# Attention with an MoE layer: biases as matmul terms, merged q/k and z steps, and a redistribution of vector work over ScalarE and GpSimd

**Trace summary.** The page is one execution under the profiler, slowest core; times in us unless marked ns, Lnnn a source line. Parts: engine busy times, 40 slices in busy tenths (PEclk is TensorE's granted clock), DMA queues, the critical chain, the costliest instruction groups (busy, mean ns, idle before and its releaser), DMA issues.

```text
span 2029.9 us, 37788 instructions
## 1 busy us (share of the span) xinstructions
PE 1872.9 (92%) x12842; PEld 1658.8 (82%) x12842; DVE 1188.9 (59%) x2494; ACT 688.6 (34%) x1317; POOL 360.6 (18%) x625
## 2 busy tenths in 40 slices
PE   3888888888389999999999999999999999999998
PEld 2777667676278889999999899999989999999998
DVE  3999899899377675444544444444444444444444
ACT  2667666666222222222222222222222222222222
POOL 4344444444300031100110110011001101100000
PEclk9999999899689999999999999999999999999999
DMA  4665655655100020010001001000100100000000
GB/s 91 85 92 93 82 85 89 84 86 68 52 4 0 1 83 1 0 42 1 1 0 42 2 0 41 1 1 0 42 2 0 41 1 1 0 0 11 21 21 32
DMA packets 80592, 65.91 MB, mean 32 GB/s; under 512 B 38665, under 2 KB 75633, under 8 KB 78449
## 3 DMA queue, kind: packets, MB, share of 16 engines
q1 hardware_dynamic: 80496, 64.66, 17.2%
HBM read 30.98 MB, written 8.39 MB: 19 GB/s over the span
## 4 chain that ended last, share of the span: by engine, by line
PE 70%; DVE 1%; issue 1%; ACT 0%; DVEq 0%; ACTq 0%
PE psum L1002 35%; PE psum L989 35%; DVE stage L945 0%; ACT h_raw L825 0%; DVE h_hi L891 0%; PE psum L1029 0%; PE psum L1049 0%; DVE h_lo L893 0%; DVE w_lo L865 0%; ACT w_hi L817 0%; DVE x L901 0%; PE psum L1039 0%; DVE bit L939 0%; DVE tried L941 0%; DVE accept L935 0%
## 5 line engine op out<-in xcount | busy, mean ns | idle before, releaser
L825 ACT ACTIVATE h_raw<-psum,b 128x512 f32<-128x512 f32 x512 | 351.9, 687 | 1092.6 <-PE psum L989 1092.6
L891 DVE CAST h_hi<-h_raw 128x512 fp32r<-128x512 f32 x512 | 224.4, 438 | 700.1 <-ACT h_raw L825 696.2
L1002 PE MATMUL psum<-w_hi,h_hi 128*128 128x256 f32 x2048 | 575.9, 281 | 3.9 <-issue 2.1
L1002 PE MATMUL psum<-w_hi,h_lo 128*128 128x256 f32 x2048 | 575.0, 281 | 0.0
L1002 PE MATMUL psum<-w_lo,h_hi 128*128 128x256 f32 x2048 | 574.6, 281 | 0.0
L989 PE MATMUL psum<-x2T_hi,w_hi 128*128 (+1 forms) x1024 | 409.5, 400 | 9.5 <-DVE w_lo L865 4.9
L1002 PEld LDWEIGHTS psum<-w_hi,h_hi 128*128 128x128 f32 x2048 | 384.5, 188 | 28.6 <-DVE h_lo L893 3.5
L1002 PEld LDWEIGHTS psum<-w_lo,h_hi 128*128 128x128 f32 x2048 | 390.7, 191 | 18.9
L989 PE MATMUL psum<-x2T_lo,w_hi 128*128 (+1 forms) x1024 | 405.1, 396 | 0.0
L989 PE MATMUL psum<-x2T_hi,w_lo 128*128 (+1 forms) x1024 | 399.0, 390 | 0.0
L1002 PEld LDWEIGHTS psum<-w_hi,h_lo 128*128 128x128 f32 x2048 | 384.5, 188 | 0.0
(11 more groups left out here) (140 smaller groups left out, 1456.7 us busy)
## 6 DMA issues: line engine op xcount, KB each, us to landing
q_stk<-q_hi SPq DMA_DIRECT2D x64, 128.0 KB, 4.2
k_stk<-k_hi SPq DMA_DIRECT2D x64, 128.0 KB, 5.0
stage<-in_w1T SPq DMA_DIRECT2D x8, 1024.0 KB, 4.7
stage<-in_w2T SPq DMA_DIRECT2D x8, 1024.0 KB, 6.8
x<-in_x SPq DMA_DIRECT2D x16, 256.0 KB, 2.6
ctx_raw<-in_ctxT SPq DMA_DIRECT2D x16, 256.0 KB, 3.4
k_stk<-k_lo SPq DMA_DIRECT2D x32, 128.0 KB, 5.0
q_stk<-q_lo SPq DMA_DIRECT2D x32, 128.0 KB, 5.5
```

The costliest lines, as they stand in the source:

```text
L825: act.activation(h_raw[j % 2][:], h_bank[j % HB], ACT.Gelu_apprx_tanh, bias=b1_now[s][:, j:j + 1]).then_inc(gelu_done, 1)
L891: dve.tensor_copy(h_hi[j % HN][:], h_raw[j % 2][:]).then_inc(h_hi_done, 1)
L1002: last = pe.matmul(y_bank[y][:, c, :], a[j % HN][:, tok], m[s][:, j, :], start=(j == 0 and i == 0 and c % 2 == 0), stop=(j == JC - 1 and i ...
```

**Old kernel.**

| what | value |
|---|---|
| time, median of 3 | 2037.54 us |
| profiled execution: its own time / span of its records | 2031.7 / 2029.9 us |
| attention part | about 25 to 540 us of the span |
| busy in 210 to 240 us: PE, DVE, ACT, POOL | 24.42, 27.88, 20.40, 13.57 us |
| the same in 450 to 480 us | 26.10, 27.95, 20.26, 13.73 us |
| one turn (one batch), steady part | 370 us / 12.25 = 30.2 us |
| granted TensorE clock in the attention part | 0.88 to 1.00 in 30 us stretches |

**Computes.**

```python
def xattn(encoded, decoded, Wq, bq, Wk, bk, Wv, bv, gamma, beta):
    q, k, v = decoded @ Wq.T + bq, encoded @ Wk.T + bk, encoded @ Wv.T + bv   # 16 heads of 16
    attn = softmax(einsum('bhqd,bhkd->bhqk', q, k))
    v = where(isnan(v), 0.0, v)
    x = einsum('bhqk,bhkd->bhqd', attn, v).reshape(B, Sq, D) + decoded
    return (x - mean(x)) * rsqrt(var(x) + 1e-5) * gamma + beta
x = x + xattn(ctx, layernorm(x), ...)
x = x + moe(layernorm(x), gate, w1, b1, w2, b2)      # 8 experts, hidden 1024
```

**Patch.** q and k share one tile, so that one ScalarE copy and one VectorE subtraction handle both, and five stacking DMAs take the place of six. The biases are added in PSUM by one more matmul for each group of products. v is copied out of PSUM by ScalarE. The floor of the softmax sum is replaced by a tiny bias in the copy of z. VectorE no longer aggregates the statistics: GpSimd forms the variances from them, and takes the root by `pow`. The sum of z and the residual moves from VectorE in slot (0, 7) to GpSimd, and its statistics to VectorE's slot (1, 1). SyncE issues the load of z (second half) behind the first stack and not ahead of it. `v_pos` shares the buffer of `xres`.

```diff
@@ SyncE
-            for dst, row, src in ((q_stk, 0, q_hi), (k_stk, 0, k_hi), (q_stk, 1, q_hi), (k_stk, 1, k_lo), (q_stk, 2, q_lo), (k_stk, 2, k_hi)):
-                sp.dma_start(dst[h][row * DH:(row + 1) * DH, :, :].bitcast(F32),
-                             src[:].bitcast(F32)).then_inc(stacked[h], 16)
+            sp.dma_start(qk_stk[h][0:DH, :, :, :].bitcast(F32), qk_hi[:].bitcast(F32)).then_inc(stacked[h], 16)
+            for row, i, src in ((1, 0, qk_hi), (1, 1, qk_lo), (2, 0, qk_lo), (2, 1, qk_hi)):
+                sp.dma_start(qk_stk[h][row * DH:(row + 1) * DH, :, i, :].bitcast(F32),
+                             src[:, i, :].bitcast(F32)).then_inc(stacked[h], 16)
...
             if live(2):
-                wait(sp, mv_done, b + 2)
+                wait(sp, root_done, ROOT_STEPS * (b - 1 - FIRST) + STATS_READ)
...
             if live(-1):
                 store_z(b - 1, 1)
-                load_z(b - 1, 1)
...
             if live(1):
                 stack(b + 1, 0)
+            if live(-1):
+                load_z(b - 1, 1)
+            if live(1):
                 stack(b + 1, 1)
@@ GpSimd
-    ROOT_STEPS = 15
+    ROOT_STEPS, STATS_READ = 9, 3
...
-            pool.tensor_scalar(ve[:], mv[:, :, :, 1], EPS, None, ALU.add).then_inc(root_done, 1)
...
+            pool.tensor_tensor(spread[:], stats[:, :, :, 1], stats[:, :, :, 4], ALU.subtract).then_inc(root_done, 1)
+            pool.tensor_tensor(total[:], stats[:, :, :, 1], stats[:, :, :, 4], ALU.add).then_inc(root_done, 1)
+            pool.tensor_tensor(squares[:], stats[:, :, :, 2], stats[:, :, :, 5], ALU.add).then_inc(root_done, 1)
...
+            pool.tensor_scalar(scaled[:], squares[:], 4.0 / D, 4.0 * EPS, ALU.mult, ALU.add).then_inc(root_done, 1)
...
+            pool.tensor_tensor(ve[:], scaled[:], spread2[:], ALU.add).then_inc(root_done, 1)
+            after(7)
+            pool.tensor_tensor(half_root[:], ve[:], power[:], ALU.pow).then_inc(root_done, 1)
...
+        def add_residual(p):
+            wait(pool, xres_ready, p + 1)
+            wait(pool, t_loaded, 16 * TB * (p + 1))
+            alone(pool, pool_passed)
+            pool.tensor_tensor(t[:], t[:], xres[:], ALU.add).then_inc(t_ready, 1)
...
+            if live(-1):
+                add_residual(b - 1)
@@ ScalarE
-            act.activation(q_hi[:], turn[:, 0, :], ACT.Identity, bias=bq[:, h:h + 1])
-            act.activation(k_hi[:], turn[:, 1, :], ACT.Identity, bias=bk[:, h:h + 1]).then_inc(qk_hi_ready, 1)
+            act.activation(qk_hi[:], turn, ACT.Copy).then_inc(qk_hi_ready, 1)
+
+        def keep_v(n):
+            wait(act, v_full, n + 1)
+            wait(act, v_ready, n)
+            act.activation(v_raw[:], turn, ACT.Copy).then_inc(v_raw_ready, 1)
...
+                    if at == (1, 0) and live(1):
+                        keep_v(n)
@@ VectorE
-            dve.scalar_tensor_tensor(q_lo[:], turn[:, 0, :], bq[:, h:h + 1], q_hi[:].bitcast(F32), ALU.add, ALU.subtract)
-            dve.scalar_tensor_tensor(k_lo[:], turn[:, 1, :], bk[:, h:h + 1], k_hi[:].bitcast(F32), ALU.add, ALU.subtract)\
-               .then_inc(qk_lo_ready, 1)
+            dve.tensor_tensor(qk_lo[:], turn, qk_hi[:].bitcast(F32), ALU.subtract).then_inc(qk_lo_ready, 1)
...
-            dve.tensor_scalar(z_sum[:], zz[:, :, :, DH], 1e-30, None, ALU.max).then_inc(z_sum_done, 1)
-            wait(dve, z_sum_done, unit + 1)
-            dve.reciprocal(z_inv[:], z_sum[:]).then_inc(z_inv_done, 1)
+            dve.reciprocal(z_inv[:], zz[:, :, :, DH]).then_inc(z_inv_done, 1)
...
-                    if (h, j) == (1, 0) and live(1):
-                        wait(dve, v_full, n + 1)
-                        wait(dve, v_ready, n)
-                        dve.tensor_tensor(v_raw[:], turn, bv[:], ALU.add).then_inc(v_raw_ready, 1)
...
-                    if (h, j) == (0, 7) and live(-1):
-                        add_residual(p)
+                    if (h, j) == (1, 1) and live(-1):
                         wait(dve, t_ready, p + 1)
                         statistics(b, AFTER, lambda i: t[:, i, :])
-                    if (h, j) == (0, 7) and (live(-1) or live(-2) or live(2)):
-                        means(b, live)
@@ TensorE
+            three(turn[:, 0, :], [... the six products of q ...],
+                  [(qk_bias[:], pick[:, h:h + 1].to_broadcast([4 * KC, S]))])
+            three(turn[:, 1, :], [... the six products of k ...],
+                  [(qk_bias[:], pick[:, KC + h:KC + h + 1].to_broadcast([4 * KC, S]))]).then_inc(qk_full, 1)
...
+                last = three(turn[:, i, :], [... the six products of v ...],
+                             [(one[:].to_broadcast([2, P]), v_bias[:])])
```

More of the change, by code:

```diff
@@ L36 @@
 N_LOGITS = TOKENS * E
-STACK_DMAS = 6
+STACK_DMAS = 5
+INF = float("inf")
 def wait(eng, sem, value):
@@ L74, in attention @@
     beta = sb("beta", [P, TB, D])
-    bv = sb("bv", [P, TB, D])
-    bq = sb("bq", [P, KC])
-    bk = sb("bk", [P, KC])
+    b_qk = sb("b_qk", [P, 2, KC])
+    b_parts = sb("b_parts", [P, 2, 2, KC], F32R)
+    qk_bias = sb("qk_bias", [4 * KC, P], F32R)
+    v_bias = sb("v_bias", [2, D], F32R)
+    pick = sb("pick", [4 * KC, 2 * KC], F32R)
+    one = sb("one", [2, 1], F32R)
+    tiny = sb("tiny", [P, 1])
     ctx_raw = sb("ctx_raw", [P, KC, S])
@@ L85, in attention @@
     xT_lo = sb("xT_lo", [P, KC, S], F32R)
-    q_hi, q_lo, k_hi, k_lo = (sb(n, [P, S], F32R) for n in ("q_hi", "q_lo", "k_hi", "k_lo"))
-    q_stk = [sb(f"q_stk{h}", [P, UH, S], F32R) for h in range(2)]
-    k_stk = [sb(f"k_stk{h}", [P, UH, S], F32R) for h in range(2)]
+    qk_hi, qk_lo = (sb(n, [P, 2, S], F32R) for n in ("qk_hi", "qk_lo"))
+    qk_stk = [sb(f"qk_stk{h}", [P, UH, 2, S], F32R) for h in range(2)]
     v_raw = sb("v_raw", [P, TB, D])
-    v_pos = sb("v_pos", [P, TB, D])
+    v_pos = xres
     v = sb("v", [P, TB, HEADS, VP])
@@ L99, in attention @@
     zT = sb("zT", [P, 2, S])
-    z_sum = sb("z_sum", [P, TB, UH])
     z_inv = sb("z_inv", [P, TB, UH])
@@ L111, in attention @@
     stats = sb("stats", [P, NORMS, TB, 6])
-    mv = sb("mv", [P, NORMS, TB, 2])
-    ve, neg_mu, root, root_a, root_b = (sb(n, [P, NORMS, TB]) for n in ("ve", "neg_mu", "root", "root_a", "root_b"))
+    power = sb("power", [P, NORMS, TB])
+    total, neg_total, spread, squares, scaled, spread2, ve, half_root = (sb(n, [P, NORMS, TB]) for n in (
+        "total", "neg_total", "spread", "squares", "scaled", "spread2", "ve", "half_root"))
     rstd, shift = sb("rstd", [P, NORMS, TB]), sb("shift", [P, NORMS, TB])
@@ L131, in attention @@
     z_stored = [sem(f"z_stored{h}") for h in range(2)]
+    bias_split, b_parts_set, bias_turned, bias_set, tiny_set = (sem(n) for n in (
+        "bias_split", "b_parts_set", "bias_turned", "bias_set", "tiny_set"))
     gate_set, const_set, root_done, xb_ready, x1_ready, v_pos_done, v_ready, ctx_hi_done, ctx_ready = (sem(n) for n in (
@@ L135, in attention @@
         "exp_done", "xT_hi_ready", "qk_hi_ready", "zT_ready", "xres_ready", "u_ready", "xhat2_ready", "xhat_ready", "x2T_hi_ready", "lgT_ready"))
[L136 to L139, removed]
+    w_split, max_done, probsT_ready, xT_lo_ready, qk_lo_ready, v_raw_ready, z_inv_done, z_ready = (sem(n) for n in (
+        "w_split", "max_done", "probsT_ready", "xT_lo_ready", "qk_lo_ready", "v_raw_ready", "z_inv_done", "z_ready"))
+    t_ready, stat_done, x2T_lo_ready, logits_ready = (sem(n) for n in (
+        "t_ready", "stat_done", "x2T_lo_ready", "logits_ready"))
     s_full, probsT_full, pv_full, z_full, xT_full, qk_full, v_full, x2T_full, lgT_full, lg_full = (sem(n) for n in (
@@ L170, in ahead, with stats_by @@
         return (b + 1, 0, j + by - UH) if live(1) else None
+    ROOT_STEPS, STATS_READ = 9, 3
+    def stats_by(b):
+        if isinstance(b, int):
+            return sum(min(max(b + k + 1, 0), B) for k in (2, -1, -2))
+        return 3 * b + 2
     def head(b, h, j):
@@ L186, in _ @@
         sp.dma_start(gate_raw[:, :, 0:E], io["gateT"]).then_inc(w_loaded, 16)
-        for name, dst in (("gamma", gamma), ("beta", beta), ("bv", bv), ("bq", bq), ("bk", bk)):
+        for i, name in enumerate(("bq", "bk")):
+            sp.dma_start(b_qk[:, i, :], io[name]).then_inc(b_loaded, 16)
+        sp.dma_start(u[0:2, 0, :], io["bv"][0:2, 0, :]).then_inc(b_loaded, 16)
+        for name, dst in (("gamma", gamma), ("beta", beta)):
             sp.dma_start(dst[:], io[name]).then_inc(b_loaded, 16)
@@ L246, in _ @@
         for h in range(2):
-            pool.memset(q_stk[h][:].bitcast(F32), 0.0)
-            pool.memset(k_stk[h][:].bitcast(F32), 0.0)
+            pool.memset(qk_stk[h][:].bitcast(F32), 0.0)
+        pool.memset(one[:].bitcast(F32), 1.0)
         pool.memset(v[:, :, :, DH + 1:VP], 0.0)
-        pool.memset(mv[:], 1.0)
+        pool.memset(stats[:], 1.0)
+        pool.memset(power[:], -0.5)
         pool.memset(v[:, :, :, DH:DH + 1], 1.0).then_inc(const_set, 1)
@@ L259, in after @@
                 alone(pool, pool_passed)
```

(80 more changed lines are left out.)

**After the run.** Change in run time: +3.1%.

The changed kernel takes 2098.36 us (median of 4 runs, 2096.07 to 2100.86) where the kernel before takes 2036.84 us: ratio 1.0313, 95% interval [1.0289, 1.0338]. It is slower by 61.5 us between these medians, and by 3.1%, or 64 us, by the ratio. The whole loss lies in the attention part: GpSimd's first operation of the experts' part starts at 626.09 us in this trace and at 561.12 us in the one before.

A forecast was written before the change was run, and what follows sets the result against it. VectorE was taken to set the pace in the attention part. Per turn, 2.8 us freed - 3 stalled + 1.1 idle absorbed was put at 0.9 to 1.2 us, some 17 us in all: 2020 us, range 1994 to 2044.

The forecast's parts named there:

- VectorE sets the pace and 2.8 us a turn are taken from it: Attention part: VectorE works about 27.5 of 30.2 us a turn; moved and merged work frees about 2.8 us, 43 us over 15.5 turns.
- The load is late and VectorE stalls some 3 us a turn in slot (1, 1), ahead of the statistics: Sum of z ready 8.9 us after the low parts in slot (0, 5), VectorE there after about 5.9: some 3 us lost.
- 3.5 + 4 + 1.28: From the low parts in slot (0, 5): 3.5 us issue, about 4 us landing of z, 1.28 us GpSimd sum.
- About 1.1 us of VectorE's other idle time goes into this stall: Of VectorE's 1.9 us idle a turn behind TensorE's transposes, about 1.1 us is absorbed, as TensorE runs ahead during the stall.
- The strongest way to the other side: Load of z lands after 5.6 us, TensorE's clock falls: over 4 us a turn lost, 2048 us; any slowdown over 0.2%: 0.18.
- Six bias matmuls at 0.12 us each hardly count: On TensorE, said to have room: six added matmuls a turn, about 0.12 us each from start to start, should hardly count.
- The sum costs 1.28 us on GpSimd: GpSimd's sum of z and the residual, after the load lands: 1.28 us, the last term of the 8.9 us.

**Why the prediction was wrong.**

The prediction was 2020 us, 17 us faster, and the measured time 2098.36 us is 61.5 us slower (64 us by the ratio of 1.0313) and outside the range of 1994 to 2044 us. The main cause of the outcome is that the load of z (the attention output of the batch before, second half) is issued behind the five DMAs of the first stack of q and k. With that one order put back, and all else of the change kept, the kernel took 2045.58 us, ratio 1.0061 in place of 1.0313: 51 of the 64 us. With that order alone changed in the kernel before, it took 2108.98 us (one run) beside 2033.04.

Point by point:

- **VectorE sets the pace and 2.8 us a turn are taken from it.** The direction holds: in a turn that took 30.2 us before and takes 35.2 us now, it was busy for 27.6 us and is for 25.4 us. That is 2.2 us, not 2.8. It then stopped being the limit. (In the sum of 2.8 us the aggregation with its wait stood at 0.67 us; its row gives (6.1 + 2.8) / 12.25 = 0.73.)
- **The load is late and VectorE stalls some 3 us a turn in slot (1, 1), ahead of the statistics.** It stalled 33.4 us in 10.5 turns, 3.2 us. That the number fits is luck: both sides of that difference were 2 us too short and cancelled. In one turn of the trace it was 11.1 us from the end of the low parts of q and k to the sum, not 8.9 (the prediction's own terms, 3.5 + 4 + 1.28, make 8.8), since the load took 6.1 us to land and not 4; and VectorE came there after 7.9 us, not 5.9; 1.4 us of that it waited for TensorE on the way (in the same turn). The Trainium skill, "DMA: Bandwidth & Descriptors", section "Queues, rings and completion order", says that each DMA engine takes the descriptors of a ring in their order; the traces agree, with 2.0 us for the load ahead of a stack and 6.1 us for the one behind it.
- **About 1.1 us of VectorE's other idle time goes into this stall, "since TensorE runs ahead meanwhile".** This is the step that failed. VectorE's idle time behind TensorE did not shrink, it grew from 2.0 us to (45.9 + 23.4) / 10.5 = 6.6 us a turn. The prediction followed the late sum as far as VectorE and stopped there. The statistics of that sum feed the chain of roots on GpSimd, and its result is due on ScalarE three slots later. In one turn of the trace the chain took 4.0 us; ScalarE waited 3.0 us for it, TensorE 3.9 us behind ScalarE and then worked at 1.2 GHz for 5 us, VectorE waited 2.4 and 2.9 us behind TensorE. Where the load was put ahead and the statistics also went back from slot (1, 1) to (0, 7), another 34 us came back, and the kernel took 2013.42 us, ratio 0.9892: the rest of the change then is a gain of 22 us. Not all of the 6.6 us is this chain: in that kernel VectorE still waited (52.8 + 0.5) / 12.4 = 4.3 us a turn for TensorE. Moved alone, with the load still late, the statistics would only have waited earlier; that was not tried.
- **The strongest way to the other side**, a later landing with TensorE at the lower clock, over 4 us a turn, 2048 us, was seen, and both of its conditions came true, a landing after 6.1 us (it had 5.6) and a granted clock of 0.50. It was sized by the first wait alone. The real loss was 35.2 - 30.2 = 5.0 us a turn net of all that was freed.
- **Six bias matmuls at 0.12 us each hardly count.** Wrong in size. With 8 or 2 rows between matmuls of 128 rows, from start to start each took 0.21 us before and 0.30 us after it, 0.5 us in all or 3 us a turn. Leaving them out gave 12 us with the load late (ratio 1.0313 to 1.0252) and 16 us with it ahead (1.0061 to 0.9983). The Trainium skill, "TensorEngine Tiling (Array Packing)", section "Tiling Modes", says that a change of the tiling mode drains TensorE; that fits the traces, in which the same matmuls padded to 128 rows stood 0.12 us apart, though no run shows that a matmul of 8 rows is such a change of mode.
- **The sum costs 1.28 us on GpSimd.** It was 1.29 us, against 0.68 us for the same sum on VectorE in the kernel before. The Trainium skill, "GPSIMD Engine Reference", section "Engine selection", counts GpSimd as about twice as slow in operations with two inputs; this trace agrees.
- **The power root was not priced.** It took 1.35 us for six elements a partition, where a product of the same size takes 0.20 us. The new chain is still shorter than the old one with its three Newton steps, 4.0 us against 6.2 us, but it starts two slots later plus the stall. What `pow` alone costs the kernel was not tried.

Only argued: why the kernel of 2013.42 us lost 15 us when its bias operands were padded with zero rows to 128 rows. With 128 rows the granted clock fell in every turn (0.94 or 0.95, 30.5 to 31.5 us a turn), with 8 and 2 rows in four of eleven, and eight of those eleven took 29.0 to 30.1 us; ScalarE's wait for the buffer that the first stack reads was 39.0 us in place of 33.2 us, and TensorE's wait for the exponentials ahead of its transposes 35.3 us in place of 9.7 us. No run gave ScalarE a second buffer. It is also open why the rest of the change brings 22 us and not the 43 us that the prediction took off for VectorE (2.8 us over 15.5 turns). Where it goes is in the trace: VectorE waits 4.2 us a turn for TensorE's transposes where it waited 1.9 us before. The bias matmuls, and the reads of the stack that the quicker kernel meets, are the candidates.

**What to carry to other kernels.**

Follow a late operand to its last consumer: here the first wait was foreseen at about its size, 3.2 us on VectorE, and more of VectorE's time, 5.3 us in the turn looked at, went in the chain that started from it, which held ScalarE's exponentials and by them TensorE. In a queue that takes its DMAs in order, a small load whose result opens a chain belongs ahead of bulk transfers that are needed later: put ahead, it was worth 51 us here, though ScalarE's waits for the stack's reads grew from 2.5 to 29.7 us in 370 us. And a step that speeds one engine up is worth what its next wait allows: a TensorE freed of 2 us a turn by padding the bias operands to 128 rows ran into the buffer of the stack and paused, its clock fell in every turn, and the kernel was 15 us slower.

**What the runs showed of the hardware that was not expected.**

- A float32r matmul with 8 rows and 256 columns between ones of 128 rows takes 0.21 us before and 0.30 us after it from start to start, with 128 rows 0.12 and 0.11 us.
- GpSimd's `pow` on 128x6 float32 took 1.35 us, `mult` on the same 0.20 us.
- GpSimd's clamps of v, 128x512 float32, took 1.49 us each with one operation (`max` 0, `min` 0). With the second operation of the change, max 0 with min of +infinity took 1.94 us, and min 0 with max of -infinity 0.61 us.
- Behind a pause of TensorE of 1.9 us the granted clock fell from 1.00 to 0.50, and it stayed there over the next pause of 3.9 us and 5.1 us of gapless work. In one kernel, two turns with a longest pause of 1.05 us each differ: in one the clock was 1.00 throughout, in the other 0.66 for the 5 us behind it.
